# Reordering the per-tile lists of VectorE, GpSimd and ScalarE in the first attention of a two-layer decoder

### Which function is being tuned?

```
def _layernorm(x): return (x - mean) / sqrt(var + eps)
# attention, 16 heads of width 8, with an additive mask common to the batch
scores = einsum('bhqd,bhkd->bhqk', Q, K) / scale + 0.3 * log(mask + 1e-6)
out    = einsum('bhqk,bhkd->bhqd', softmax(scores), V) @ Wo + bo
x = x + out
# cross term: a running sum over the context, r = 0.9 * r + ctx * ctx
x = x + layernorm(x) * r
# experts: 8 routed (top 2) and one shared, gated products
x = x + experts(layernorm(x))
...
x = second layer (x)
```

### Which lines change?

VectorE's list: `shift` comes before `cross`. GpSimd's list: the first six `part_up` come nearly first in ticks 4 to 9, with a wait for the maximum of that tick's tile (`topped`), where they stood nearly last. ScalarE's list: the experts' normalisation (`normalise_front`) starts in tick 6 in place of tick 5 and stands before the exponentials; the cross term's normalisation (`normalise_cross`) stands right behind the exponentials in place of behind `front` and `part_up`. No arithmetic is changed.

```diff
--- before.py
+++ after.py
@@ -304,7 +304,7 @@
         BY_VECTOR = range(2, JT)
         scale = HD ** -0.5
 
-        BODY, LATER, ADD_LATER = 10, 3, 4
+        BODY, LATER, ADD_LATER, PART = 10, 3, 4, 4
         LOGITS = (BODY, BODY + 5)
         MIX = (BODY + 4, BODY + EX + 4)
 
@@ -418,6 +418,10 @@
                     .then_inc(front_low, 1)
 
             def part_up(ei):
+                if ei < UP_RING:
+
+                    pool.wait_ge(topped, min(PART + ei + 1, NT))
+                    apart(pool, apart_pool)
                 pool.wait_ge(up_high_ready, ei + 1)
                 apart(pool, apart_pool)
                 pool.tensor_tensor(up_low[:, ei], up[:, ei % UP_RING], up_high[:, ei].bitcast(F32), ALU.subtract).then_inc(up_low_ready, 1)
@@ -459,11 +463,11 @@
                     step_of().then_inc(latent_step, 1)
 
             spread_keys(0)
-            at_ticks(pool, (6 + JT - 1, 1, lambda _: part_rows(JT - 1)), (5, NT, lambda i: expert_invert(pool, i)),
+            at_ticks(pool, (6 + JT - 1, 1, lambda _: part_rows(JT - 1)), (PART, UP_RING, part_up), (5, NT, lambda i: expert_invert(pool, i)),
                      (2, 1, lambda _: spread_keys(1)),
                      (3, NT, lambda i: cross_invert(pool, i)), *late(6, lambda i: i == JT - 1 or part_rows(i)),
                      *each((2, 5), bias_rows), (BODY + ADD_LATER, 2 * EX - LAST, add), (NEXT, 2, lambda k: next_invert(pool, k)),
-                     (4, UP_RING, part_up), (BODY + 2, EX - UP_RING, lambda k: part_up(UP_RING + k)), (COMBINE, len(COMBINED), combine))
+                     (BODY + 2, EX - UP_RING, lambda k: part_up(UP_RING + k)), (COMBINE, len(COMBINED), combine))
             pool.wait_ge(next_in, 16)
 
         @block.tensor
@@ -893,7 +897,7 @@
             keys(0)
             spread_keys(0)
             part_mask()
-            at_ticks(dve, (3, NT, normalise), *each(LOGITS[:1], route_scores), (BODY, 2 * EX, products), (5, NT, cross), (0, NT, shift),
+            at_ticks(dve, (3, NT, normalise), *each(LOGITS[:1], route_scores), (BODY, 2 * EX, products), (0, NT, shift), (5, NT, cross),
                      (3, NT, residual),
                      (2, 1, lambda _: spread_keys(1)), (1, 1, bias_row), (0, 2, run_context),
                      *each(LOGITS[1:], lambda _: route_scores(1)), *each(LOGITS[:1], route_pick), *each(LOGITS[:1], route_mix, 1),
@@ -1076,9 +1080,9 @@
             at_ticks(act, *each(LOGITS[:1], route_exponentials), (BODY, 2 * EX, body), (ASK, 1, lambda _: gate(2 * EX - 1)),
                      (0, 1, lambda _: keys(1)), (0, 1, lambda _: [values(s) for s in range(2)]),
                      (0, 2, square_context), (3, NT, evacuate_outputs), (1, NT, evacuate_weights), (1, 1, lambda _: queries(1)),
-                     (0, NT, exponentials), (2, 1, lambda _: spread_keys(1)), (2, 2, evacuate_context), *late(6, front),
-                     (3, UP_RING, part_up), (BODY + 1, EX - UP_RING, lambda k: part_up(UP_RING + k)), (4, NT, normalise_cross),
-                     *late(5, normalise_front), *each(LOGITS[1:], lambda _: route_exponentials(1), 1), *each(MIX, evacuate_mix),
+                     *late(6, normalise_front), (0, NT, exponentials), (4, NT, normalise_cross), (2, 1, lambda _: spread_keys(1)),
+                     (2, 2, evacuate_context), *late(6, front), (3, UP_RING, part_up), (BODY + 1, EX - UP_RING, lambda k: part_up(UP_RING + k)),
+                     *each(LOGITS[1:], lambda _: route_exponentials(1), 1), *each(MIX, evacuate_mix),
                      (BODY + LATER, 2 * EX - 1, weigh), (ASK + 1, 1, lambda _: weigh(2 * EX - 1)), (NEXT + 1, 2, normalise_next),
                      (NEXT + 3, 1, evacuate_next), (NEXT + 4, 1, evacuate_keys), (ASK, 2, lambda k: [queries_next(HP // 2 * k + n) for n in (0, 2)]))
```

### What did one profiled run look like?

How to read it: one execution, slowest core, us unless ns; L and a number is a source line. 1 busy time by engine, 2 the same in 40 slices (tenths; PEclk the granted TensorE clock), 3 DMA queues, 4 the chain that set the end, 5 groups by cost and what they waited for, 6 DMA issues and landing times. The chain is left out here.

```text
span 385.3 us, 9438 instructions; the slowest of 8 cores (379.8 to 385.3 us)
## 1 busy us (share of the span) xinstructions
PE 340.1 (88%) x3630; PEld 268.2 (70%) x3630; DVE 264.8 (69%) x589; ACT 219.8 (57%) x416; POOL 160.5 (42%) x237
## 2 busy tenths in 40 slices
PE   2788878988999999958799988899999999999994
PEld 0445656766888887554587776767677688888884
DVE  3666687579979886549996449769662468565554
ACT  3976746467797787746268736337756454222220
POOL 4423378643834445339666416719931220000000
PEclk9998988999999999989999999899999999999999
DMA  7600001210000000065000003000301010000000
GB/s 193 221 2 0 3 3 26 119 38 3 0 3 0 3 1 0 3 185 203 3 3 2 2 2 114 2 0 4 111 2 56 0 56 2 2 2 27 0 2 28
DMA packets 4670, 13.70 MB, mean 36 GB/s; under 512 B 1289, under 2 KB 1426, under 8 KB 4370
## 3 DMA queue, kind: packets, MB, share of 16 engines
q1 hardware_dynamic: 4626, 13.10, 10.5%
HBM read 12.57 MB, written 0.52 MB: 34 GB/s over the span
## 5 line engine op out<-in xcount | busy, mean ns | idle before, releaser
L1977 ACT ACTIVATE kept_qT<-two_bank 128x512 f32<-128x512 f32 x32 | 19.0, 597 | 45.5 <-PE two_bank L45 45.5
L1810 DVE TENSOR_TENSOR kept_qT<-two_bank,kept_qT 128x512 f32<-128x512 f32 x32 | 21.8, 690 | 21.6 <-PE two_bank L45 19.8
L435 POOL TENSOR_TENSOR kept_x<-one_key_memory,kept_x 128x512 f32<-128x512 f32 x18 | 24.1, 1341 | 25.4 <-ACT one_key_memory L1014 22.0
L43 PE MATMUL one_bank<-kept_xnT_high,one_up_high 128*128 128x512 f32 x72 | 29.6, 412 | 3.8 <-DVE one_key_memory L845 3.6
L845 DVE SCALAR_TENSOR_TENSOR one_key_memory<-one_bank,one_up_b,one_key_memory 128x512 f32<-128x512 f32 x36 | 26.1, 747 | 9.6 <-ACT one_key_memory L1014 9.4
L1635 PEld LDWEIGHTS two_bank<-two_key_memory,kept_qT 128*128 128x128 f32 x256 | 30.6, 192 | 1.4 <-issue 0.3
L1635 PE MATMUL two_bank<-two_key_memory,kept_qT 128*128 128x128 f32 x256 | 31.2, 275 | 0.2 <-DVE kept_x L1823 0.2
L1014 ACT ACTIVATE one_key_memory<-one_bank,one_up_b 128x512 f32<-128x512 f32 x36 | 24.3, 693 | 9.8 <-PE one_bank L45 8.7
L45 PE MATMUL one_bank<-kept_xnT_high,one_up_low 128*128 128x512 f32 x72 | 28.2, 391 | 0.0
L44 PE MATMUL one_bank<-kept_xnT_low,one_up_high 128*128 128x512 f32 x72 | 28.1, 391 | 0.0
L43 PE MATMUL two_bank<-kept_xnT_high,two_up_high 128*128 128x512 f32 x64 | 26.6, 416 | 0.0
(11 more groups left out here) (329 smaller groups left out, 924.1 us busy)
## 6 DMA issues: line engine op xcount, KB each, us to landing
one_up<-in_up SPq DMA_DIRECT2D x3, 768.0 KB, 8.0
two_ao_memory<-in_up SPq DMA_DIRECT2D x4, 512.0 KB, 3.9
two_wout<-in_xout SPq DMA_DIRECT2D x1, 1024.0 KB, 11.1
two_key_memory<-in_down SPq DMA_DIRECT2D x1, 1024.0 KB, 4.6
kept_latent_w<-in_latent_w SPq DMA_DIRECT2D x1, 576.0 KB, 7.3
one_down_memory<-in_down SPq DMA_DIRECT2D x1, 576.0 KB, 6.4
kept_x<-in_x SPq DMA_DIRECT2D x2, 256.0 KB, 5.8
one_r_memory<-in_ctxT SPq DMA_DIRECT2D x1, 512.0 KB, 8.1
```

Of the source, the lines that this page charges most:

```text
L43: pe.matmul(out, w_high, m_high, start=True, stop=False)
L435: pool.tensor_tensor(rows, weighed[:, n % RING], rows, ALU.add).then_inc(added, 1)
L1810: dve.tensor_tensor(hidden[:, m % RING, hf, :], bank[:, H_BANK + 2 * hf + 1, :], first[:, m % RING, hf, :], ALU.mult)\
L1977: act.activation(first[:, m % RING, hf, :], bank[:, H_BANK + 2 * hf, :], ACT.Silu).then_inc(first_ready, 1)
```

### How long did it take before?

| what | value |
|---|---|
| time, median of 2 runs | 385.96 us (384.83 to 387.09) |
| the profiled execution's own time | 387.11 us |
| its span (slowest core; all cores) | 385.3 us (379.8 to 385.3) |
| busy share PE, DVE, ACT, POOL | 88%, 69%, 57%, 42% |
| VectorE's maximum of tile 4, 5, 6, 7 starts at | 43.22, 50.02, 55.70, 61.71 us |
| the subtraction of tile 7 starts at, takes | 62.93, 1.23 us |
| first expert product on TensorE | 76.16 us |
| DVE busy in 80 to 90 us, 90 to 100 us | 8.94, 9.69 us |
| PE busy in 50 to 60 us, 90 to 100 us, 100 to 120 us | 7.47, 9.18, 19.25 us |

### What happened to the run time?

The kernel now needs 1.0% more time.

The changed kernel takes 389.74 us (median of 11 runs, 388.63 to 392.50) against 386.83 us (median of 10 runs) for the kernel before. The ratio is 1.010, with a 95% interval of 1.0071 to 1.0129: about 3.9 us slower, where 382.8 us was forecast. Some runs fall in a slower state (2 of the 10 of the kernel before, none of the changed kernel's), so every ratio here, and every difference in us taken from it, compares the means of the other runs (390.3 and 386.4 us here) and not the medians.

The account below looks back on a forecast made before the run. The prediction took a loop through VectorE and ScalarE to bound the attention in ticks 5 to 7, not TensorE. It summed 385.96 - 4.0 (idle time won) + 0.8 (transposes' waits) = 382.8 us, range 379.3 to 386.2 us.

Parts of the forecast that it names:

- TensorE may wait some tenths for each: I take 0.8 us in all.: Norms for tiles 4 to 7, now in their transposes' tick behind the body's activations, make TensorE wait: 0.8 us given back.
- Tile 5's maximum 2.5 us earlier: On VectorE, with shift first, tile 5's maximum no longer waits behind the cross term and starts about 2.5 us earlier.
- 4.0 us by tile 7's maximum: Tile 5's 2.5 us, plus 0.6 and 0.9 us as the next two periods fall to about 5.1 us: 4.0 us.
- the count of idle time: VectorE's idle time in the attention's ticks, counted as won: 2.5 us at tile 5, then 0.6 and 0.9 us.
- I leave its length alone: From tile 7's subtraction to the first expert product TensorE's own work rules; length unchanged, bodies start near 72.2 us.
- The forecast's way to the other side: GpSimd's long operations stretch moved cross terms, transposes' waits cost over 1 us in four ticks: 4.0 us eaten, 387 us.

### Why was the prediction wrong?

The main cause of the slower time is ScalarE's order. The experts' normalisation of tiles 5 to 7 was moved from the tick ahead of its transpose into the same tick, behind the expert body's activations. TensorE, whose products set the pace there, then waits 1.00, 1.00 and 0.99 us for it (ticks 12 to 14), and the stretch from the first expert product to the sixth body is 27.15 us in place of 24.6 us on all eight cores. With those three norms alone put back a tick and the rest of the change kept, the kernel took 387.36 us (1.0019 of the kernel before, interval 0.9992 to 1.0045, where the change stood at 1.0100), so without them the change costs nothing that can be measured; with the norms alone moved in the kernel before, the stretch grew to 27.1 us and the kernel took 388.08 us (1.0046, interval 1.0012 to 1.0080).

That the rest of the change then brings no gain is a second matter, and the larger part of the miss. The forecast counted on 4.0 us less ahead of the expert products; that stretch became 0.6 us longer in the mean. GpSimd's operations stretched VectorE's cross terms, and the wait that VectorE's new order took away came back further on.

Step by step:

- **"TensorE may wait some tenths for each: I take 0.8 us in all."** The mechanism was right, the size was not: the term measured 2.6 us. The length can be read off the rows: after the third of a body's four groups of products ScalarE still does an activation of 0.69 us, a gate of 0.62 us and the norm of 0.48 us, while TensorE has 0.7 us of products left. The first of the three waits costs nothing, because TensorE waited there before as well (1.45 us for VectorE's product of the body before): ScalarE's first activation of the fourth body still comes 15.7 us after the first expert product. The two that follow cost about 1.3 us each.
- **Tile 5's maximum 2.5 us earlier.** Right: from tile 4's maximum to tile 5's it took 6.80 us and takes 4.32 us on most cores (4.47 and 4.49 us on two).
- **4.0 us by tile 7's maximum.** It was 1.5 us. The periods after tile 5 were to fall to about 5.1 us; they are 5.50 and 7.19 us. The cross term's addition of tick 6, 0.29 us before, took 2.35 us, because GpSimd's addition on latent_w (2.42 us, from 55.11 us) lay over it. The low part put beside the subtraction does leave the subtraction alone (1.23 us), but it doesn't end with it: the multiplications behind it took 0.87 us in tick 5 and 1.19 us in tick 7, where such an operation takes 0.29 us alone. With the long addition in tick 8 the distance from tile 4's to tile 7's maximum fell from 17.0 to 15.9 us, and the kernel took 387.27 us (1.0029, interval 0.9998 to 1.0060). With VectorE's order alone changed, in the kernel before, it was 15.35 us: 3.15 us were gained, with one addition still stretched to 1.25 us. Without that stretch of 0.96 us the gain would have been about 4.1 us (an estimate), so the count of idle time was sound, and what failed is that the operations of GpSimd beside the moved cross terms were left out of the sum. There a low part of 1.32 us stood ahead of GpSimd's long addition and met the cross term's addition; the change had moved that low part into an earlier place, and the long addition took its turn.
- **"I leave its length alone"** (tile 7's subtraction to the first product). This failed for a reason that the diff shows. The cross term moved behind the subtraction, and the division that TensorE's next transposes need stands behind both. On the slowest core tile 5's division starts 2.9 us after tile 7's subtraction has ended; before, it was 0.8 us. Counted from tile 4's maximum it starts 22.35 us in, where it was 21.71 us: the start that the maxima won is gone at this row. TensorE no longer waits 2.77 us once for a subtraction; it waits 1.35, 1.61 and 1.24 us for divisions. From tile 7's maximum to the first product went 12.85 us on seven of eight cores before; now 14.2 us is the least. With VectorE's order alone changed, it took 14.5 us on the two cores whose granted clock stayed at 1.00 up to the products: the order lengthens this stretch by 1.6 us without any loss of clock.
- **The clock.** On the changed kernel's core 5 the granted clock was 0.58 between 66 and 70 us and 0.66 between 70 and 75 us, time spent partly at 1.2 GHz and partly at 2.4 GHz; eight dummy matmuls took 3.76 us where they take 2.10 us at 2.4 GHz. TensorE had waited three times for divisions within about 14 us before this; on six cores the clock fell between 61 and 63 us, after two of the three. Where the stretch falls matters: on the four quickest cores it was over by 68 us, on the two slowest it lasted from about 66 to 73 us. Before the change the clock fell on all eight cores too, after the wait of 2.77 us, but between 50 and 58 us, where VectorE set the pace; one core, the slowest, had a second stretch between 64 and 68 us, and it took 1.6 us longer to the products than the other seven. In the changed kernel the slowest cores are 2.8 us behind the quickest (34.0 against 31.2 us from tile 4's maximum to the first product). With the three waits filled by dummy matmuls the slowest came down to 32.1 us, but the kernel's time, 388.92 us, isn't told apart from that of the change: this part is seen in the traces, not proved in the time.

The sum that was measured, as means over the cores: 0.6 us ahead of the first product, 2.6 us in the bodies, and 0.3 us less in the rest and the random start, 2.9 us of span. The slowest core sets the time, and the scatter ahead of the products adds to it. GpSimd's new order and the cross normalisation's new place were not run alone. Together they cost rather than gain ahead of the products: with VectorE's order alone the first product comes 31.1 us after tile 4's maximum in the mean, and 32.3 us with all of the change but the late norms.

The forecast's way to the other side (stretched cross terms, and waits of over 1 us at the transposes in each of four ticks) is near what happened, with waits of 1.00, 1.00 and 0.99 us in three ticks; it was priced at 387 us and left outside the range of 379.3 to 386.2 us.

The Trainium skill, "SBUF — State Buffer", section "Who interferes with whom", states that a VectorE instruction with two SBUF inputs contends with a GpSimd instruction that reads SBUF, and one with at most one SBUF input, outside the two-port modes, does not. The trace agrees on both: the cross term's addition (both inputs in SBUF) ended at 57.69 us, 0.16 us after GpSimd's addition, and the subtraction, which has one input in PSUM, stayed at 1.23 us beside a low part.

### What carries over to other kernels?

When a producer is moved into the same step as its consumer on another engine, list what stands ahead of it in its own engine's order, add up those durations, and compare them with what the consumer has left to do: here 1.8 us against 0.7 us, in a stage that the consumer bounds. When two blocks of one engine are swapped, follow what stands behind the block that moved back, and the next engine's wait for it: here one wait of 2.77 us became three of 1.2 to 1.6 us. Before an idle time is counted as won, look at what other engines' operations will lie beside the moved ones: the short operations of the cross term, with both inputs in SBUF, lasted here until 0.15 us after the GpSimd operation that they met, so GpSimd's long ones belong beside others.

### What did the runs show of the hardware?

A 128x128 addition on VectorE, 0.29 us alone, took 2.35 us beside one 2.42 us operation of GpSimd, and 1.25 us when only a 1.3 us operation lay there. In both it ended 0.15 to 0.16 us after GpSimd's operation.

TensorE's granted clock fell below 1.00 on all eight cores of the changed kernel between 60 and 75 us, after two or three waits of only 1.2 to 1.6 us each, and at different moments on cores that ran the same program: from tile 4's maximum to the first product took 31.2 us on some and 34.0 us on others. With those waits filled by dummy matmuls four cores kept 1.00, and four fell all the same between 60 and 68 us. The Trainium skill, "TensorE: Matmul & The Clock Gate", section "What's actually happening", states that the throttled state is the default and that activity lifts it. The four cores that kept 1.00 agree with it; the other four show that this filling was not enough for every core.
